# Delta-rule attention: convolution taps of q and k accumulated in PSUM, and another order at the start of a slot

**Profile.** How to read it: one execution, slowest core, us unless ns; L and a number is a source line. 1 busy time by engine, 2 the same in 40 slices (tenths; PEclk the granted TensorE clock), 3 DMA queues, 4 the chain that set the end, 5 groups by cost and what they waited for, 6 DMA issues and landing times. The chain is left out here.

```text
span 905.0 us, 19919 instructions; the slowest of 8 cores (894.2 to 905.0 us)
## 1 busy us (share of the span) xinstructions
PE 760.0 (84%) x8034; PEld 576.8 (64%) x8034; DVE 554.7 (61%) x1105; ACT 455.8 (50%) x765; POOL 290.2 (32%) x268
## 2 busy tenths in 40 slices
PE   5599999999999984987776888898888788747977
PEld 3377777777877752855643666666666576537845
DVE  5567776667878762533337878687878854312522
ACT  4444444455555531422396565665856734435921
POOL 1124432223324222300105535555446444001540
PEclk9677878789999996999866768778988869758988
DMA  4755457644464005100024413110100000005000
GB/s 124 176 176 151 143 142 202 178 118 131 116 155 101 27 5 170 45 0 1 1 70 153 107 49 106 60 50 14 49 13 3 3 2 3 1 11 185 1 1 12
DMA packets 26058, 69.11 MB, mean 76 GB/s; under 512 B 5392, under 2 KB 12072, under 8 KB 24424
## 3 DMA queue, kind: packets, MB, share of 16 engines
q1 hardware_dynamic: 25968, 67.85, 25.8%
HBM read 66.57 MB, written 0.41 MB: 74 GB/s over the span
## 5 line engine op out<-in xcount | busy, mean ns | idle before, releaser
L890 POOL TENSOR_TENSOR rot<-pr 128x512 f32<-128x512 f32 x64 | 84.0, 1316 | 208.1 <-DVE pr L822 206.3
L2318 POOL TENSOR_TENSOR k_kqp<-k_kqp,k_e 128x256 f32<-128x256 f32 x112 | 95.1, 868 | 163.2 <-PE bank L1805 134.4
L578 ACT ACTIVATE sq<-bank 128x512 f32<-128x512 f32 x64 | 38.1, 597 | 100.6 <-PE bank L400 100.6
L1732 PE MATMUL bank<-x_t,kda_qkv 128*128 128x256 f32 x192 | 66.9, 512 | 3.3 <-ACT k_rn L2023 1.6
L2128 DVE SCALAR_TENSOR_TENSOR k_conv<-k_raw,kda_taps,k_conv 128x256 f32<-128x256 f32 x96 | 66.5, 733 | 5.1 <-ACT k_conv L1978 3.9
L400 PE MATMUL bank<-x_t,w_c 128*128 128x256 f32 x256 | 67.4, 411 | 0.0
L400 PE MATMUL bank<-x_t,w_b 128*128 128x256 f32 x256 | 64.3, 410 | 0.0
L1732 PEld LDWEIGHTS bank<-x_t,kda_qkv 128*128 128x128 f32 x192 | 50.1, 268 | 16.0 <-issue 5.4
L400 PEld LDWEIGHTS bank<-x_t,w_b 128*128 128x128 f32 x256 | 53.1, 208 | 9.0 <-issue 0.5
L453 PE MATMUL bank<-rot 64*128 64x256 f32 (+1 forms) x512 | 57.7, 369 | 0.0
L822 DVE SCALAR_TENSOR_TENSOR pr<-bank,bc_norm_w,cs 128x512 f32<-128x512 f32 x64 | 46.3, 744 | 17.8 <-PE bank L426 17.8
(11 more groups left out here) (342 smaller groups left out, 1707.2 us busy)
## 6 DMA issues: line engine op xcount, KB each, us to landing
w_b<-in_ssm_b SPq DMA_DIRECT2D x16, 512.0 KB, 4.4
w_c<-in_ssm_c SPq DMA_DIRECT2D x16, 512.0 KB, 6.6
alphas<-ssm_alpha_rows SPq DMA_DIRECT2D x16, 512.0 KB, 6.7
kda_qkv<-in_kda_qkv SPq DMA_DIRECT2D x8, 768.0 KB, 5.3
w_th<-in_ssm_th SPq DMA_DIRECT2D x16, 256.0 KB, 4.6
dtb<-ssm_dt_rows SPq DMA_DIRECT2D x32, 128.0 KB, 6.7
kda_fg<-in_kda_fg SPq DMA_DIRECT2D x9, 256.0 KB, 5.7
arena<-in_xm_q SPq DMA_DIRECT2D x2, 1024.0 KB, 8.7
```

What stands on the lines that cost most here:

```text
L578: nc.scalar.activation(sq[:, g, half, :], c.bank[:, 2 * g + half, :], ACT.Square).then_inc(s[sqd], 1)
L890: nc.gpsimd.tensor_tensor(rot[:, k % 2, g, par, :], pr[:, g, 2 * par, :], pr[:, g, 2 * par + 1, :], op).then_inc(s["rot_done"], 1)
L1732: last = nc.tensor.matmul(c.bank[:, g, T * b:T * (b + 1)], w.qkv[k % 2][:, b, j, g, :], c.x_t[:, j, :], start=j == 0, stop=j == KD - 1)
L2318: last = nc.gpsimd.tensor_tensor(right, right, factor.broadcast_to([P, g, m]), ALU.mult)
```

**Old kernel.**

| | before |
|---|---|
| median of the timed runs | 918.0 us (909.91 and 926.08) |
| profiled execution, its time / its span | 907.01 us / 905.0 us (cores 894.2 to 905.0) |
| PE busy in the span | 760.0 us (84%) |
| DVE busy | 554.7 us (61%) |
| ACT busy | 455.8 us (50%) |
| POOL busy | 290.2 us (32%) |
| level products of the stage, first and last start | 475.5 and 751.4 us |
| granted clock of the slowest core, mean | 0.836 |

**Reference program.**

```python
def causal_conv_silu(x, w, b):
    xp = jnp.pad(jnp.swapaxes(x, 1, 2), ((0, 0), (0, 0), (KC - 1, 0)))
    y = lax.conv_general_dilated(xp, w[:, None, :], (1,), 'VALID', feature_group_count=D)
    return jax.nn.silu(jnp.swapaxes(y, 1, 2) + b)

def step(S, inp):                       # scan over t
    qt, kt, vt, gt, bt = inp
    S = S * jnp.exp(gt)[..., None]
    vd = (vt - jnp.einsum('bhkv,bhk->bhv', S, kt)) * bt[..., None]
    S = S + kt[..., None] * vd[:, :, None, :]
    return (S, jnp.einsum('bhkv,bhk->bhv', S, qt))

q = causal_conv_silu(x @ Wq, conv_q_w, conv_q_b)   # k and v likewise
g = -exp(A_log) * softplus(x @ Wfa @ Wfb + dt_bias); beta = sigmoid(x @ Wb)
o = kda_scan(l2norm(q) * SCALE, l2norm(k), v, g, beta)
out = (o * rsqrt(mean(o * o) + EPS) * o_norm_w * sigmoid(gate)).reshape(b, t, D) @ Wo
```

**Modification.** The three taps that VectorE adds for q and k, and ScalarE's first tap ahead of them, now work in place in the projection's own bank (0 or 1); v stays in `conv`. The Silu reads the banks. ScalarE waits for its own copy to `raw` before the first tap overwrites the bank. On VectorE the addition of the output to x moves from ahead of level 0 to behind it. On TensorE the u product moves behind the pairs of level 1, and on ScalarE the copy of u moves behind the pieces of the same level.

```diff
+    (one more semaphore: raw_kept)
@@ slot_pe, in the loop over levels
-                if is_step(n - 2):
+                if is_step(n - 2) and lv:
                     outputs_pe(pe, n - 2, lv)
...
                 if is_step(n) and lv + 1 < LEVELS:
                     pairs(pe, n, lv + 1)
+                if is_step(n - 2) and lv == 0:
+                    outputs_pe(pe, n - 2, lv)
@@ ScalarE
         def keep_projection(act, k, g):
             act.wait_ge(s["proj_done"], 3 * k + g + 1)
-            nc.scalar.activation(raw[:, g, :, 3:], c.bank[:, g, :].rearrange("p (b t) -> p b t", b=2), ACT.Copy)
+            nc.scalar.activation(raw[:, g, :, 3:], c.bank[:, g, :].rearrange("p (b t) -> p b t", b=2), ACT.Copy).then_inc(s["raw_kept"], 1)
+
+        def taken(g):
+            return c.bank[:, g, :] if g < 2 else conv[:, 2]
 
         def first_tap(act, k, g):
+            act.wait_ge(s["raw_kept"], 3 * k + g + 1)
...
-                last = nc.scalar.activation(conv[:, g, half], c.bank[:, g, half], ACT.Identity, scale=taps[:, 3:4],
+                last = nc.scalar.activation(taken(g)[:, half], c.bank[:, g, half], ACT.Identity, scale=taps[:, 3:4],
...
-                nc.scalar.activation(act_out[:, 0:2], conv[:, 0:2], ACT.Silu).then_inc(s["silu_done"], 1)
+                nc.scalar.activation(act_out[:, 0:2], c.bank[:, 0:2, :], ACT.Silu).then_inc(s["silu_done"], 1)
@@ slot_act
-                if lv < 4:
+                if 0 < lv < 4:
                     if is_step(n - 2):
                         outputs_act(act, n - 2, lv)
                     front(front_act, act, n, lv)
@@ VectorE, convolve
-                    out = conv[:, g, T * b:T * (b + 1)]
+                    out = taken(g)[:, T * b:T * (b + 1)]
@@ slot_dve
-            if is_step(n - 3):
-                outputs_dve(dve, n - 3, OUT)
             for lv in range(LEVELS):
...
                     if lv == 0:
                         start_inverse(dve, n)
+                if is_step(n - 3) and lv == 0:
+                    outputs_dve(dve, n - 3, OUT)
```

More of the change, by code:

```diff
@@ L1642, in kda @@
     osq, orn = w.spare[:, 0], w.spare[:, 1]
-    names = ("set zeroed low_rank low_rank_kept neg_a proj_done conv0 g_done z_done tail_done low_done ln1_done "
+    names = ("set zeroed raw_kept low_rank low_rank_kept neg_a proj_done conv0 g_done z_done tail_done low_done ln1_done "
              "sp_done a_done gt_done sg_done tap silu_done silu_v vt_done v_kept beta_saved beta_done sq_done ssq_done ln_done "
```

**Estimate beforehand.** No engine was taken as full: each slot is a chain of levels handed between TensorE, GpSimd and VectorE. Order 9 plus taps 4 minus ScalarE's wait 1 made 12 us; from 907 to 918 us this gave 902, range 887 to 915.

**Effect.** New time over old: 0.9734, so faster.

The changed kernel took 887.22 us (median of 11 runs), the kernel before, run beside it, 906.95 us (median of 10). These medians take in runs in which the cores of one die had a lower clock and were some per cent slower; with runs free of that compared alone, the ratio is 0.9734, with a 95% interval of 0.9687 to 0.9781, so faster by 2.66%, about 24 us. (The 918.0 us ahead of the prediction were two runs, 909.91 and 926.08.) The forecast was 902 us by a sum of 12 us.

The account below looks back on a forecast made before the run.

Parts of the forecast that it names:

- The step that failed: Delta-rule stage, taps of q and k: about 20 us less of VectorE, mostly slack behind TensorE's projection, credited 4 us.
- The taps' own times: Taps of q and k, accumulator in the bank: each near the 485 ns median, about 20 us less of VectorE.
- The order: Slot's start: level 0 scaling of k inside VectorE's wait for the output product; 1.3 to 1.6 us in six slots, 9 us.
- a denser TensorE: TensorE's clock: a denser TensorE may get a lower clock and give some of the gain back; no size given.
- ScalarE's wait for its own copy: ScalarE, ahead of the first tap: an extra wait, 24 times, costing about 1 us in all.
- The feared case: Bank taps of 740 ns or more delay levels 1 and 2, late addition delays u: 925 us; slower by over 2%: 0.05.

**Why the prediction was wrong in size.**

**The main cause.** The gain has two parts of nearly the same size, and the prediction priced one of them at a third. With the taps alone in the banks the stage was 12.9 us shorter (283.0 to 270.1 between the first own product and the last cross product); with the order alone 11.2 us; with both 22.2 us. The whole kernel took 897.75 us with the taps alone and 896.29 with the order alone, against 906.26; with both it gained 2.66%, about 24 us (ratio 0.9734, 0.9687 to 0.9781). The prediction had 4 us for the taps, 9 for the order, 1 back for a new wait of ScalarE: 12 us and 902 us.

**The step that failed** was the price of the 20 us saved on taps: they were taken as mostly slack, "since TensorE's projection ends later", and credited with 4 us, where they gave 12.9. TensorE's wait for VectorE's scaling of k, 28.0 us on core 3 and 34.2 on core 5 before, was 14.3 and 9.5 with the taps alone in the banks, and 33.9 and 27.8 with the order alone. Two readings went wrong in that step.
- It was read from a slot in which the granted clock was 0.74. There the projection of v took 3.62 us and ended after the taps. At the full clock it takes 1.89 us and ends first: TensorE then idled 0.89 us for VectorE's scaling of k, and that stood behind taps of 5.63 us. In the changed kernel the six taps take 2.70 us, and the pairs of level 3 start 2.5 us sooner by the taps alone.
- The slot stood for all. In the first three slots no output product is there, and the taps alone shortened them by 3.2, 1.5 and 2.5 us (30.8 to 27.6, 35.9 to 34.4, 36.3 to 33.8): 7.2 us, the larger part of the 12.9. In the first of them TensorE had idled 2.46 us for the scaling behind the taps. The granted clock was higher there too (0.72 before and 0.81 after in the first), and no run separates what that gave. In the later ones a slot at the full clock gains 1.8 us by the taps (36.7 to 34.9), and one at 0.95, low at the projection of q ahead of the last level, 1.4 (35.9 to 34.5).

**The taps' own times** were foreseen: near the median of 485 ns, about 20 us less of VectorE. They took 450 to 491 ns, and 24.7 us less in all. What slowed them was GpSimd, whose scaling and additions fill most of the time beside a slot's first six taps (4.46 of 5.63 us): with its three additions beside the taps cut from 512 columns to 32, and the taps left in SBUF, six took 3.73 us instead of 5.63, and the stage fell to 270.4 us, about what the taps in the banks gave. Before the first slot, with GpSimd idle, six taps in SBUF took 2.7 us. The Trainium skill, SBUF — State Buffer, section "Who interferes with whom", says why: a VectorE instruction with two SBUF inputs contends with a GpSimd instruction that reads SBUF, one with at most one SBUF input, outside its two-port modes, does not. These traces agree: in SBUF a tap took up to 1492 ns, with its accumulator in the bank never over 491.

**VectorE did not keep all of it.** The conflict with GpSimd moved on to other VectorE instructions with two operands in SBUF: the scaling of k, the factors' product and the start of the inverse took 15.4 us more in the changed kernel, 7.2 with the taps alone and 7.8 with the order alone. VectorE's busy time in the whole kernel fell by 19.2 us with the taps alone (554.7 to 535.5), near the 20 predicted, and with both by 6.6 only (548.1). The prediction didn't have this. What it costs in time was not separated: with the taps alone 1.8 of the 2.5 us gained at level 3 reached the end of a slot at the full clock.

**The order** was priced at 9 us, 1.3 to 1.6 us in each of six slots, and gave 11.2. There are five slots with an output product ahead of their levels, not six. At the full clock such a slot went from 36.7 to 35.1 us, so five of them make about 8 us. The rest lies in slots whose clock was higher than before (38.2 to 34.5 us at 0.91 and 0.95, 39.4 to 36.1 at 0.76 and 0.84), so the sum came near in part by luck. That the pairs of level 1 would start 1.6 us sooner was right: 3.2 instead of 4.8 us behind the own products. That the projections would follow about 1.3 us sooner came out at 1.0: the gate's product ahead of them (L1763) went from 7.7 to 6.7 us behind the own products. The prediction did not part its two moves; the runs do. At a clock of 0.95, VectorE's addition moved alone made a slot 1.0 us shorter (the stage 3.4 us), the u product moved alone 0.1 us (the stage 282.2 us, the kernel 906.65 against 904.44), and together they made it 1.5 us shorter. The addition moved alone also brought six taps in SBUF from 5.63 to 3.54 us, when they began 1.5 us ahead of GpSimd's scaling and not with it. So the two parts of the change bear on the same conflict; singly they gave 24.1 us of stage, together 22.2.

**The clock went the other way.** The prediction feared that a denser TensorE would get a lower clock. On core 5 the four slots with outputs had 1.00, 0.91, 0.95 and 0.76 of the full clock before, and 1.00, 1.00, 1.00 and 0.83 after. Of the 14.0 us that these slots gained, 11.6 are there at the full clock (36.7 to 33.8 us each), and 2.4 are left for the clock and whatever else differs. The clock's part is not simple: before, a slot at 0.95 was 0.7 us shorter than one at 1.00; in it two VectorE instructions were nearly done when GpSimd began, and took 0.69 and 0.68 us instead of 0.99 and 1.10. On all eight cores of the changed kernel's profiled execution the fourth to sixth slots took 33.5 to 33.8 us; before, they took 35.8 to 39.6 us. Why the clock fell less was not shown, and no run here separates it.

**ScalarE's wait for its own copy**, priced at 1 us in all, put the first tap 0.63 us behind the copy's start instead of 0.48 (medians), so about 3.6 us of ScalarE over 24 of them. It was not tried by itself.

**The feared case**, taps of 740 ns or more in the bank, did not come.

**What to carry to other kernels.**

Ask of a contended instruction which operand can leave SBUF: an accumulator kept in the PSUM bank it came from took six taps from 5.63 to 2.70 us without less work. Starting them 1.5 us ahead of the neighbour's work took them to 3.54, and thinning that work to 3.73. Look also at what runs beside the neighbour afterwards: here 7.2 of the 24.7 us that the taps saved came back on other instructions with the taps alone, 15.4 with the whole change. Before calling time on one engine slack against another, take a slot in which TensorE has its full clock, and one of each kind of slot; here a slot at 0.74 made TensorE look like the limit. When two orders on two engines feed the same level, test them together too: of a slot at a clock of 0.95 one alone took 1.0 us, the other 0.1, both 1.5.

**What the runs showed of the hardware.**

- Beside VectorE's taps, GpSimd's additions of 32 columns took 0.95 us for two, those of 512 columns 2.85 us, so a sixteenth of the columns left a third of the time.
- A tap that shares SBUF with GpSimd is not slowed by a fixed factor: in the kernel before six taps took from 2.7 to 5.6 us by what lay beside them, and the longest single one 1492 ns. In the bank all lay within 41 ns of each other.
- A slot with a lower clock was not always longer: 36.7 us at 1.00 against 35.9 at 0.95 in the kernel before, and 35.1 against 34.4 with the new order alone, where the clock was low at the projection of q ahead of the last level.
- With the whole change the stage took 260.3 to 261.3 us on seven of the eight cores; with the taps alone, where the late slots vary with the clock, it took 265.7 to 276.4 us, so a difference of a few us between two kernels is not to be read from one core.
